# Shared weights in six loads behind the first gathers, and token normalisation moved from POOL to VectorE

### What does this kernel compute?

```python
h = tok(x)                                  # 32 images, 37 tokens each, 256 values
h = h + attn0(layernorm(h))
h = h + experts0(layernorm(h))              # 8 experts, one for each token
h = h + attn1(layernorm(h))                 # latent attention, 8 heads
z = layernorm(h)                            # the "tokens" that are normalised in the change
h = h + experts1(z) + shared(z)
# shared(z) = (silu(z @ gate_w.T) * (z @ up_w.T)) @ down_w.T
# gate_w, up_w: 1024 x 256;  down_w: 256 x 1024 (1 MB each)
```

### What was edited?

The three loads of 1 MB become six of 512 KB. The sync engine issues each of the six behind its own wait for one gather (gathers 0 to 5); before, all three were issued behind the last expert tile's multiplications and ahead of every wait for a gather. TensorE waits for each weight by itself. POOL's loop inside the second attention keeps the softmax's multiplication alone; the subtraction of the mean and multiplication by the reciprocal deviation of ten token tiles are done by VectorE, one step of its loop behind the statistics, with the `normalise_part` that it already uses elsewhere (one 128x256 tensor_scalar for each tile).

```diff
-        loads["shared"] = [(g_raw, rows("L1_ffn_shared_gate_w")), (up_raw, rows("L1_ffn_shared_up_w")),
-                           (d_raw, rows("L1_ffn_shared_down_w"))]
+        for w, raw, name in (("g", g_raw, "gate"), ("up", up_raw, "up"), ("d", d_raw, "down")):
+            n = raw.shape[1] // 2
+            loads[f"shared_{w}"] = [(raw[:, n * i:n * i + n, :], rows(f"L1_ffn_shared_{name}_w")[:, n * i:n * i + n, :])
+                                    for i in range(2)]
...
             unrolled(NT0, (rows0, 0), (b2_rows, 1))
-            sp.wait_ge(hid_mm[0], 2 * NT0)
-            sp.wait_ge(spare_hidden_ready, NT0)
-            load(sp, "shared")
             for t in range(NT):
                 sp.wait_ge(gathered[t], 16)
+                if t < 6:
+                    load(sp, ("shared_g", "shared_up", "shared_d")[t // 2], slice(t % 2, t % 2 + 1))
             load(sp, "gate_up", slice(0, GATE_UP_LATE))
...
-            def normalise_tokens(part):
-                pool.wait_ge(ln_sd, parts_before(3) + part + 1)
-                for t in range(*parts_of(3)[part]):
-                    pool.tensor_scalar(xn[:, t, :], h[:, t, :], meanvar[:, t, 0:1], rstd[:, t:t + 1],
-                                       ALU.subtract, ALU.mult).then_inc(xn_ready, 1)
-
-            for at in range(PAIRS + HEADS1 + 1):
-                if 1 <= at <= PAIRS:
-                    normalise1(at - 1)
-                for part, (t0, t1) in enumerate(parts_of(3)):
-                    if LAST_PAIR[t1 - 1] + HEADS1 + 1 == at:
-                        normalise_tokens(part)
+            for i in range(PAIRS):
+                normalise1(i)
...
-            for at in range(PAIRS + HEADS1):
+            for at in range(PAIRS + HEADS1 + 1):
                 if 1 <= at <= PAIRS:
                     sums1(at - 1)
...
-                for t0, t1 in parts_of(3):
+                for part, (t0, t1) in enumerate(parts_of(3)):
+                    if LAST_PAIR[t1 - 1] + HEADS1 + 1 == at:
+                        normalise_part(3, part)
                     if LAST_PAIR[t1 - 1] + HEADS1 == at:
                         dve.wait_ge(o_taken, NT + t1)
                         stats_of(t0, t1)
...
             def turn_shared_weights():
-                arrived(pe, "shared")
                 for v in range(12):
+                    arrived(pe, ("shared_g", "shared_up", "shared_d")[v // 4])
```

### What did one profiled run look like?

One profiled execution on the slowest core, in us unless ns is written; L12 is line 12 of the kernel. 1 busy time (PEld: TensorE's weight loads), 2 busy tenths in 40 slices (PEclk: granted clock), 3 DMA queues, 4 the chain that ended last, 5 costly groups with the idle time before them and its releaser, 6 DMA issues.

```text
span 621.5 us, 11179 instructions
## 1 busy us (share of the span) xinstructions
PE 551.7 (89%) x3852; PEld 345.6 (56%) x3852; DVE 272.4 (44%) x632; ACT 233.1 (38%) x658; POOL 119.6 (19%) x181
## 2 busy tenths in 40 slices
PE   2997988999986889999997487999899899989998
PEld 1786446888864534555444333776464633334496
DVE  4667352557424044444441732565226145442321
ACT  0565693554521134434443534466321022221100
POOL 3000204443000601000000600235301411116000
PEclk9999995999965689999997789599979999999999
DMA  9869747222385211111116294000610212203020
GB/s 207 212 187 322 233 193 272 53 52 45 53 252 203 89 41 38 49 50 45 52 31 219 84 377 164 1 2 1 205 66 18 95 52 70 85 35 93 2 69 11
DMA packets 67030, 67.29 MB, mean 108 GB/s; under 512 B 25849, under 2 KB 57183, under 8 KB 66946
## 3 DMA queue, kind: packets, MB, share of 16 engines
q1 hardware_dynamic: 62840, 56.11, 29.2%
q0 software_dynamic: 3296, 8.79, 4.0%
q10 hardware_dynamic: 842, 1.71, 1.3%
HBM read 51.73 MB, written 14.85 MB: 107 GB/s over the span
## 4 chain that ended last, share of the span: by engine, by line
PE 65%; issue 12%; DVE 7%; ACT 6%; DMA 4%; POOL 4%; SPq 2%; ACTq 0%; DVEq 0%; POOLq 0%
PE psum L2025 22%; PE psum L1667 18%; PE psum L1678 11%; PE psum L1881 3%; PE psum L1919 2%; PE psum L1896 2%; DMA arena<-in_L_tok_b_proj 2%; PE psum L2096 2%; POOL sorted_x L700 1%; PE psum L2077 1%; PE psum L1773 1%; SPq L487 1%; POOL xn L741 1%; DMA arena<-sorted_x 1%; PE psum L2126 1%
## 5 line engine op out<-in xcount | busy, mean ns | idle before, releaser
L2025 PE MATMUL psum<-arena 128*64 x448 | 151.5, 482 | 6.4 <-ACT arena L1003 3.7
L2025 PE MATMUL psum<-xn,arena 128*64 128x256 f32 (+1 forms) x344 | 102.6, 441 | 0.0
L1678 PE MATMUL psum<-ident,arena 128*128 128x128 f32 (+2 forms) x559 | 87.1, 291 | 16.5 <-POOL ones_row L643 4.9
L2025 PEld LDWEIGHTS psum<-arena 128*64 128x64 f32 x448 | 58.4, 141 | 75.1 <-issue 61.1
L1678 PEld LDWEIGHTS psum<-ident,arena 128*128 128x128 f32 (+2 forms) x559 | 62.7, 149 | 53.8 <-issue 29.6
L1667 PE MATMUL psum<-xT,arena 128*128 128x512 f32 (+1 forms) x240 | 85.2, 510 | 0.5 <-DVE arena L1540 0.5
L1667 PE MATMUL psum<-arena 128*128 128x256 f32 (+1 forms) x240 | 63.4, 421 | 10.8 <-DMA arena<-in_L_tok_b_proj 7.2
L1667 PEld LDWEIGHTS psum<-xT,arena 128*128 128x128 f32 x240 | 42.5, 196 | 39.4 <-issue 37.9
L1667 PEld LDWEIGHTS psum<-arena 128*128 128x128 f32 (+1 forms) x240 | 46.9, 202 | 23.9 <-issue 10.2
L711 POOL DMA_DIRECT2D sorted_y<-arena x30 | 18.8, 627 | 177.9 <-DVE arena L1533 118.1
L1003 ACT ACTIVATE arena<-psum,b1T 128x64 f32<-128x64 f32 x208 | 43.9, 361 | 17.1 <-PE psum L1678 17.1
(11 more groups left out here) (198 smaller groups left out, 785.5 us busy)
## 6 DMA issues: line engine op xcount, KB each, us to landing
arena<-in_L_ffn_w SPq DMA_DIRECT2D x16, 1024.0 KB, 9.1
arena<-in_L_ffn_gate_up_proj SPq DMA_DIRECT2D x16, 512.0 KB, 9.4
arena<-in_L_ffn_down_proj SPq DMA_DIRECT2D x8, 512.0 KB, 6.7
arena<-sorted_x SPq DMA_DIRECT2D x30, 128.0 KB, 2.0
sorted_y<-arena POOLq DMA_DIRECT2D x30, 128.0 KB, 2.0
sorted_x<-arena SPq DMA_DIRECT2D x3, 1024.0 KB, 8.4
arena<-in_x SPq DMA_DIRECT2D x12, 192.0 KB, 13.8
contexts<-arena SPq DMA_DIRECT2D x16, 128.0 KB, 1.8
```

Source lines behind the costliest of these rows:

```text
L1678: return pe.transpose(dst, src, ident[0:ident_n, 0:ident_n])
L2025: last = pe.matmul(dst[r], left[:, r], right, start=c == 0, stop=c == len(lefts) - 1)
```

### How long did it take before?

| what | value |
| --- | --- |
| median of 3 runs | 621.24 us (619.01 to 629.46) |
| profiled execution, its own time | 623.07 us |
| its span | 621.5 us |
| TensorE busy | 551.7 us (89%) |
| VectorE busy | 272.4 us (44%) |
| ScalarE busy | 233.1 us (38%) |
| POOL busy | 119.6 us (19%) |
| granted TensorE clock, mean | 0.918 |
| granted clock, 340-357 / 357-372 / 384-404 / 404-440 us | 0.77 / 0.80 / 0.66 / 1.00 |

### What happened to the run time?

Run time went up by 2.4%.

The changed kernel took 633.25 us (median of 10 runs, 624.58 to 711.11) beside 621.25 us for the kernel before (10 runs): ratio 1.0242, 95% interval 1.0156 to 1.0328. The ratios here compare only those runs of each kernel that lie within 1.5% of its fastest, so this one is above the 1.019 of the two medians, and the run at 711.11 us, with a granted TensorE clock of 0.758, is not in it. The kernel is slower, clear of the noise; whether by more than 2% the interval leaves open. The profiled execution took 631.96 us, its span is 630.2 us, at a granted clock of 0.919 (0.918 before).

What follows compares the result with a forecast made beforehand. It took a chain from last expert tile through gathers, VectorE's statistics and ScalarE's deviation to the latents as the bound: 5.5 us later, less 1.5 (clock) and 1.5 (attention), about 2.5 us slower, 624 us, range 616 to 632.

Steps and rivals of the forecast that it cites:

- Early loads cost nothing: Before the gathers: the three shared loads lay in the shadow of the last expert tile and held up nothing.
- The mechanism, deviations held behind the twelve copies: In ScalarE's program: deviations stand behind its copies of turned weights, so the first moves from 350.15 to about 359.
- The landing of the weights and the turning left behind it: Shared weights: last 512 KB takes 3 to 4.5 us, lands near 356; down weight's four groups follow, twelfth copy near 359.
- The gathers, which the prediction left as they were: Ahead of the sixth load: the sixth gather has landed by 352.0, the time VectorE's add showed before the change.
- The rest of the chain: From first deviation to first latent product: part 0, part 2's adds and statistics, part 1's normalisation, some 5 us.
- The clock that was to give back 1.5 us: First four latent products: TensorE at work just before, so nearer 1.88 us than 3.57; about 1.5 us may come back.
- The attention, where the normalisation on VectorE was to win 1.5 us: Second attention: POOL's normalisation held TensorE 1.8 us in all, VectorE has room for its tiles; 1.5 us gained.
- 5.5 less 1.5: Stretch to first latent product: start near 364 instead of 358.3, 5.5 us later, less 1.5 us from TensorE's clock.

### Why the prediction had the direction right and the size wrong

The prediction was 624 us, 3 us slower, in a range of 616 to 632 us; 633.25 us were measured, 12 us over the kernel before, with a ratio of 1.0242 (1.0156 to 1.0328).

The main cause: the shared weights now arrive beside and behind the gathers instead of ahead of them, and their turning (128x128 transposes on TensorE, each group copied out of PSUM by ScalarE) stands ahead of the tokens in the programs of TensorE and of ScalarE. The deviations of the first token tiles, and behind them the normalisation, the transposes and the latents, wait for weights that this chain does not use. Before, the turning ran from 339.79 to 347.72 us, while TensorE had no token work; now TensorE was idle for 12.71 us until 353.04 and then turned until 363.3. From the first gather to the first latent product it took 25.54 us instead of 15.48: 10.1 us more, of which the span shows 8.7 net (0.5 us more came before it, and 1.9 us were won behind it, 1.3 of them behind the attention, where the cause is not shown). With the loads alone put back to the old place the stretch took 15.36 us again and the time 0.9998 of the kernel before (0.9952 to 1.0045).

- Early loads cost nothing: right. The prediction said that the three loads had lain in the shadow of the last expert tile. With them there again, and all else as changed, the time was that of the kernel before.
- The mechanism, deviations held behind the twelve copies: right. The first deviation went from 7.33 to 20.54 us behind the first gather. With the turning and the copies moved behind the second attention's keys, the loads as late as ever, the first latent product came at 17.77 us.
- The landing of the weights and the turning left behind it: this is the step that failed. The prediction let only the last 512 KB count. It put their landing at 356, 13.2 us behind the first gather, with an issue at an unchanged sixth gather and 3 to 4.5 us of transfer; the four groups of the down weight were then left, and the twelfth copy ended near 359, 16.2 us behind the first gather. It ended at 363.97, 20.6 us behind. The weight in the middle was already too late: the up weight held TensorE until 357.90, later than the prediction had the last one, and eight groups, not four, were left, which took another 6.1 us. The last load did land late as well, at 360.75, 17.4 us behind the first gather, since the gathers that release the loads came later (the sixth tile was added at 11.19 us instead of 9.21) and the load took 6.2 us (354.51 to 360.75). But TensorE's pairs of groups followed each other by 1.44, 1.45 and 1.44 us across this landing, and with the normalisation on POOL again, or the deviations among the copies, TensorE waited 1.5 and 1.6 us for the up weight and not at all for the last load, and the last copy came later still, at 22.4 us.
- The gathers, which the prediction left as they were: they came later by 2 us, but that is a small part of the loss. With other loads of the same size behind the gathers and the shared weights early, the gathers were just as slow, and the first latent product came only 2.3 us later than before (17.74 us). VectorE waited 2.5 us for the third gathered tile, in that kernel and in the changed one, where it had waited 0.8. The Trainium skill's page "DMA: Bandwidth & Descriptors", section "Queues, rings and completion order", says that each DMA engine goes round between the queues that have work for it, a packet at a time. The trace agrees in so far as gathers on POOL's queue took longer beside loads on the sync engine's; in what order an engine took the packets is not shown here.
- The rest of the chain: right. From the end of the last copy to the first latent product it took 4.9 us, where 5 had been put. With the deviations placed among the copies it took 2.6 us: ScalarE's order holds some 2.3 us of the delay in these two profiles, part of which may be the higher clock of the second, and the rest stands in TensorE's order, whose first token transpose comes behind all twelve groups.
- The clock that was to give back 1.5 us, because TensorE would have been at work just before: it gave nothing. The first four latent products took 3.57 us in both kernels. TensorE did end its turning at the full clock (1.00 from 357.9 to 363.3 us), but between the turning and the latents it stood idle again, 1.65 and 1.33 us for VectorE's normalisation, and from 365 to 373 us the granted clock was 0.62.
- The attention, where the normalisation on VectorE was to win 1.5 us: 0.7 us won (56.03 instead of 56.74 us). TensorE's waits for POOL's normalisation, 1.8 us, are gone, but in the last step of the loop VectorE waits for a deviation ahead of an add of heads, and TensorE waits 1.4 us for that add instead of 0.6. With the normalisation given back to POOL and the loads left late, the kernel took 1.0214 (1.0149 to 1.0279): this half of the change neither caused the loss nor could pay for it.

In sum the trace has +10.1 us for the stretch to the first latent product, where 5.5 less 1.5 had been put, and -0.7 for the attention, where -1.5 had been. Of the 6 us too many in that stretch some 4.5 are the late last copy and 1.5 the clock. A profile is one execution: the two others with the same late loads and their edit elsewhere had their last copy 1.8 us later than the changed kernel's. So a median loss of 12 us beside a profile's 8.7 is not out of line, but the remainder was not traced run by run.

### What carries over to other kernels?

Before a load is moved later, look at what stands behind its consumer in that engine's own program, not only at when its data are needed: here three megabytes whose products come some ninety microseconds later held back a chain that never reads them. Ask which of several late loads is waited for, and how much work is left behind it: here it was the second of three, with eight of twelve groups to go. Loads that are released by gathers and run beside them made those gathers 2 us later here, so their landing couldn't be read from loads that had run without gathers. If a late load is wanted, its consumer has to move with it in every in-order program, and to a place where its work hides; moved to just ahead of the first scores, the turning only paid its 8.9 us there, where before the change it had run in TensorE's idle time.

### What did the runs show of the hardware?

- Six loads of 512 KB, each behind a gather, took 14.6 us from the first issue to the last landing (346.17 to 360.75), against 11.0 us in the kernel before, where three loads of 1 MB were issued back to back (issues at 326.05 to 327.25 in its timeline) and the last landed 9.8 us behind its issue. The prediction had left the gathers where they were; with such loads beside them, of these weights or of others, the sixth tile came 2 us later.
- Part of the attention's first 20 us runs at the lower clock or not, and what decides it is open. In the 20 us from the first scores the mean granted clock was 0.66 in the kernel before, in the changed one and in the four variants with loads at the old place, POOL's normalisation, other loads or the turning behind the keys; the changed kernel's slices of 5 us have 1.00, 0.58, 0.50 and 0.56, where 0.50 is the level of 1.2 GHz. In the one profile of the variant with deviations placed ahead it was 1.00, that is 2.4 GHz throughout, and the stretch from first scores to first shared product took 49.03 us instead of 54.8 to 56.7. Some 6 to 8 us hang on this. That variant had run its first latent products at the full clock, but the other kernels, too, began their scores at 0.96 to 1.00 in the first 5 us, so this alone does not tell them apart; whether that edit brings it about or the execution happened to have it stays open.
